# Relation-coefficient set-up moved and split, base fills reordered, padding tile left out of the indexed transfers

## The edit

The table `comp` is cleared and loaded in the check stage instead of the preparation, and `own_type` and the selection matrix `pick` are made there too, `pick` on ScalarE instead of VectorE and in the unused tail of `coef`. In the preparation GpSimd splits `comp` into three bf16 parts that add up to it, `onehot` is stored as bf16, and each f32 matmul of a chunk becomes three bf16 matmuls that accumulate. SyncE issues all weight and bias loads before the fills, and makes three fills there instead of nine (`FILLS_MIDDLE` 11 to 5), so that 44 instead of 38 are left for the relational pass, still four a step. Tile 391 of 0 to 391 holds padding only; its gathers and scatters are no longer issued in any pass, and the waits count without it.

```diff
+    LIVE = -(-E // P)
-    FILLS_MIDDLE = 11
+    FILLS_MIDDLE = 5
@@ check stage @@
+        pick = flat_coef[:, T * B - CHUNKS * GROUPS * R // 2:T * B].bitcast(BF16).rearrange(
+            "p (n g r) -> p n g r", g=GROUPS, r=R)
 def _(pool):
+    nc.gpsimd.memset(comp[:], 0.0).then_inc(s_pool, 1)
...
+    nc.gpsimd.iota(own_i[:], [[0, GROUPS], [1, R]], base=0, channel_multiplier=0).then_inc(s_pool, 1)
 def _(dve):
+    nc.vector.tensor_tensor(own[:], own_i[:], ident[:], ALU.mult).then_inc(s_own, 1)
+    dve.wait_ge(s_own, 1)
+    nc.vector.reduce_sum(own_type[:], own[:], AX.X).then_inc(s_own, 1)
 def _(act):
+    act.wait_ge(s_pool, COMP_CLEARED)
+    for g in range(GROUPS):
+        act.dma_start(comp[g * R:(g + 1) * R, g * B:(g + 1) * B], w_comp).then_inc(s_comp, DMA)
     act.wait_ge(s_set, ONES_SET)
     nc.scalar.activation(warm[:], ones[:, 0:1], ACT.Sqrt)
+    act.wait_ge(s_pool, IDENT_MADE)
+    nc.scalar.activation(pick, ident[:, 0:CHUNKS * GROUPS].rearrange("p (n g) -> p n g", g=GROUPS)
+                         .unsqueeze(3).to_broadcast([P, CHUNKS, GROUPS, R]), ACT.Copy)
     act.wait_ge(s_bias_row, DMA)
     nc.scalar.activation(fill_rows[:]...
@@ preparation @@
+            onehot = st.enter_context(nc.sbuf_tensor("onehot", [P, CHUNKS, ROW], BF16))
+            comp_parts = st.enter_context(nc.sbuf_tensor("comp_parts", [P, 3, GROUPS * B], BF16))
 def _(act):
-    act.wait_ge(s_iotas, 2)
-    nc.scalar.activation(own[:, 0, :], own_i[:], ACT.Copy).then_inc(s_cast, 1)
-    for g in range(GROUPS):
-        act.dma_start(comp[g * R:(g + 1) * R, g * B:(g + 1) * B], w_comp).then_inc(s_comp, DMA)
 def _(sp):
     sp.dma_start(w_basis[:], basis_w.rearrange("b i o -> i b o")).then_inc(s_w, DMA)
     sp.dma_start(hb_col[:], h_bias.unsqueeze(1)).then_inc(s_w, DMA)
-    for m in range(FILLS_EARLY, FILLS_MIDDLE):
-        wait_filled(sp, m - 2)
-        fill(sp, m)
...
     sp.dma_start(w_r[:], lin_r_w.rearrange("l i o -> i l o")).then_inc(s_w, DMA)
+    for m in range(FILLS_EARLY, FILLS_MIDDLE):
+        wait_filled(sp, m - 2)
+        fill(sp, m)
 def _(pool):
-    nc.gpsimd.iota(own_i[:], [[0, GROUPS], [1, R]], base=0, channel_multiplier=0).then_inc(s_iotas, 1)
+    pool.wait_ge(s_comp, GROUPS * DMA)
+    rests = (comp[:], comp_rest[:, 0, :], comp_rest[:, 1, :])
+    for k in range(3):
+        if k:
+            nc.gpsimd.tensor_tensor(rests[k], rests[k - 1], comp_parts[:, k - 1, :],
+                                    ALU.subtract).then_inc(s_split_comp, 1)
+            pool.wait_ge(s_split_comp, 2 * k)
+        nc.gpsimd.tensor_copy(comp_parts[:, k, :], rests[k]).then_inc(s_split_comp, 1)
+        pool.wait_ge(s_split_comp, 2 * k + 1)
 def _(dve):
-    nc.vector.tensor_copy(pick[:], ident[:, 0:CHUNKS * GROUPS]...
-    link(nc.vector.tensor_tensor(own[:, 1, :], own[:, 0, :], ident[:], ALU.mult))
-    link(nc.vector.reduce_sum(own_type[:], own[:, 1, :], AX.X))
 def coefs(n):
     for c in range(QUADS):
-        last = nc.tensor.matmul(coef_ps[n % 2][:, c * GROUPS * B:(c + 1) * GROUPS * B],
-                                onehot[:, n, c * P:(c + 1) * P], comp[:], start=True, stop=True)
+        for k in range(3):
+            last = nc.tensor.matmul(coef_ps[n % 2][:, c * GROUPS * B:(c + 1) * GROUPS * B],
+                                    onehot[:, n, c * P:(c + 1) * P], comp_parts[:, k, :],
+                                    start=(k == 0), stop=(k == 2))
@@ every pass: relational, node, both layers @@
+        def live(t):
+            return t < LIVE
+        def tiles_upto(m, ring, tiles):
+            return sum(min(tiles, LIVE - k * tiles) for k in range(m % ring, m + 1, ring))
-                            gather_x(m, j)
+                            if live(m * HALF + j):
+                                gather_x(m, j)
...
 def scatter(m, j):
+    if not live(t):
+        return
```

More of the change, by code:

```diff
@@ L87, in gnn_kernel @@
     GROUPS = P // R
+    assert T - 1 <= LIVE <= T and LIVE % HALF
     assert T % (4 * HALF) == 0 and BLOCKS == HALVES // 2 * WALK and BLOCKS % SLOTS >= 2
@@ L182, in gnn_kernel @@
         row_tables = (src_i[:], dst_i[:], typ_i)
+        CHUNKS = -(-ROWS // GROUPS)
+        flat_coef = coef[:].rearrange("p t b -> p (t b)")
+        pick = flat_coef[:, T * B - CHUNKS * GROUPS * R // 2:T * B].bitcast(BF16).rearrange(
+            "p (n g r) -> p n g r", g=GROUPS, r=R)
+        own_type = sb("own_type", [P, 1])
+        s_comp = sem("comp_loaded")
         warm = sb("warm", [P, 1])
@@ L193, in gnn_kernel @@
             pad = st.enter_context(nc.sbuf_tensor("pad", [1, 2, EP - E], I32))
+            own_i = st.enter_context(nc.sbuf_tensor("own_i", [P, P], I32))
+            own = st.enter_context(nc.sbuf_tensor("own", [P, P], F32))
             total = st.enter_context(nc.psum_tensor("total", [1, 1], F32))
@@ L196, in gnn_kernel @@
             COLUMNS_SET, TAILS_SET, ONES_SET, DOWNS_SET, PADS_SET = 3, 6, 7, 8, 10
-            s_id = sem("ident_zeroed_then_made")
+            s_pool = sem("comp_cleared_ident_made_own_listed_others_set")
+            COMP_CLEARED, IDENT_MADE, OWN_LISTED = 1, 3, 4
+            s_own = sem("own_type_steps")
             s_dst = sem("dst_loaded")
@@ L226, in _ @@
                 def _(pool):
-                    nc.gpsimd.memset(ident[:], 0.0).then_inc(s_id, 1)
-                    pool.wait_ge(s_id, 1)
+                    nc.gpsimd.memset(comp[:], 0.0).then_inc(s_pool, 1)
+                    nc.gpsimd.memset(ident[:], 0.0).then_inc(s_pool, 1)
+                    pool.wait_ge(s_pool, IDENT_MADE - 1)
                     nc.gpsimd.affine_select(out=ident[:], in_=ident[:], compare_op=ALU.not_equal, fill=1.0, base=0,
-                                            pattern=[[-1, P]], channel_multiplier=1).then_inc(s_id, 1)
-                    for a in (bias_rest, comp, ones_bf, zero_row):
-                        nc.gpsimd.memset(a[:], 1.0 if a is ones_bf else 0.0).then_inc(s_id, 1)
+                                            pattern=[[-1, P]], channel_multiplier=1).then_inc(s_pool, 1)
+                    nc.gpsimd.iota(own_i[:], [[0, GROUPS], [1, R]], base=0, channel_multiplier=0).then_inc(s_pool, 1)
+                    for a in (bias_rest, ones_bf, zero_row):
+                        nc.gpsimd.memset(a[:], 1.0 if a is ones_bf else 0.0).then_inc(s_pool, 1)
                 @block.vector
@@ L244, in _ @@
                     nc.vector.memset(pad[:, 1, :], NOWHERE).then_inc(s_set, 1)
+                    dve.wait_ge(s_pool, OWN_LISTED)
+                    nc.vector.tensor_tensor(own[:], own_i[:], ident[:], ALU.mult).then_inc(s_own, 1)
+                    dve.wait_ge(s_own, 1)
+                    nc.vector.reduce_sum(own_type[:], own[:], AX.X).then_inc(s_own, 1)
                     dve.wait_ge(s_set, DOWNS_SET)
@@ L396, in gnn_kernel, with tiles_in_all @@
         s_rel_gathered = [nc.alloc_semaphore(f"gathered{g}_rel") for g in range(X_RING)]
+        def live(t):
+            return t < LIVE
+        def tiles_upto(m, ring, tiles):
+            return sum(min(tiles, LIVE - k * tiles) for k in range(m % ring, m + 1, ring))
+        def tiles_in_all(slot, ring, tiles):
+            return sum(min(tiles, LIVE - k * tiles) for k in range(slot, T // tiles, ring))
         def gather_x(m, j):
@@ L426, in gnn_kernel @@
             QUADS = ROW // P
-            CHUNKS = -(-ROWS // GROUPS)
             typ_r = row("typ_r", BF16)
[L429 to L433, removed]
+            onehot = st.enter_context(nc.sbuf_tensor("onehot", [P, CHUNKS, ROW], BF16))
+            comp_parts = st.enter_context(nc.sbuf_tensor("comp_parts", [P, 3, GROUPS * B], BF16))
+            comp_rest = st.enter_context(nc.sbuf_tensor("comp_rest", [P, 2, GROUPS * B], F32))
             coef_ps = [st.enter_context(nc.psum_tensor(f"coef_ps{k}", [P, 512], F32)) for k in range(2)]
@@ L439, in gnn_kernel @@
             carry_ps, carry_back = carry_both[0:1, 0:P], carry_both[:, P:P + 1]
-            s_w, s_bias, s_comp = sem("weights_loaded"), sem("bias_loaded"), sem("comp_loaded")
+            s_w, s_bias, s_split_comp = sem("weights_loaded"), sem("bias_loaded"), sem("comp_split_steps")
             s_iotas, s_cast = sem("iotas_ready"), sem("casts")
-            s_made = sem("src_pick_kept_run_degree_made")
-            SRC, PICK, KEEP, RUN, DEGREE = 1, 2, 3, 4, 5
+            s_made = sem("src_kept_run_degree_made")
+            SRC, KEEP, RUN, DEGREE = 1, 2, 3, 4
             s_v = sem("row_steps")
@@ L465, in _ @@
                     nc.scalar.activation(index[:], index_i[:], ACT.Copy).then_inc(s_cast, 1)
-                    act.wait_ge(s_iotas, 2)
-                    nc.scalar.activation(own[:, 0, :], own_i[:], ACT.Copy).then_inc(s_cast, 1)
                     nc.scalar.activation(here[:], dst_i[:], ACT.Copy).then_inc(s_cast, 1)
-                    for g in range(GROUPS):
-                        act.dma_start(comp[g * R:(g + 1) * R, g * B:(g + 1) * B], w_comp).then_inc(s_comp, DMA)
```

(35 more changed lines are left out.)

## What the kernel has to compute

```python
edge_index = jnp.stack([src, dst])
h = relu(layernorm(x))
W = einsum('rb,bio->rio', w_comp, weight)          # w_comp 16 x 8, weight 8 x 128 x 128
msg = einsum('ni,rio->rno', h, W)[edge_type_16, src]
x = x + segment_sum(msg, dst, num_segments=100000) + h_bias
h = relu(layernorm(x))
h = leaky(h @ enc_w + enc_b)
for l in range(2):                                 # inv_deg = 1 / max(in-degree, 1)
    agg = segment_sum(h[src], dst, num_segments=100000) * inv_deg
    h = leaky(agg @ lin_l_w[l] + lin_l_b[l] + h @ lin_r_w[l])
x = x + h
```

## Where the time went without the edit

| | |
|---|---|
| median of 3 runs | 3290.53 us (3290.3 to 3303.92) |
| profiled execution, its own time | 3288.05 us |
| its span | 3286.1 us |
| TensorE busy | 2446.3 us (74%) |
| VectorE busy | 2876.7 us (88%) |
| ScalarE busy | 1934.8 us (59%) |
| GpSimd busy | 2406.3 us (73%) |
| mean granted TensorE clock | 0.914 of full speed |
| DMA | 963.86 MB, 293 GB/s over the span |

### One profiled run, no edit

The page is one execution under the profiler, slowest core; times in us unless marked ns, Lnnn a source line. Parts: engine busy times, 40 slices in busy tenths (PEclk is TensorE's granted clock), DMA queues, the critical chain, the costliest instruction groups (busy, mean ns, idle before and its releaser), DMA issues. The chain is left out here.

```text
span 3286.1 us, 50134 instructions
## 1 busy us (share of the span) xinstructions
PE 2446.3 (74%) x13961; PEld 1813.3 (55%) x13961; DVE 2876.7 (88%) x8392; ACT 1934.8 (59%) x4969; POOL 2406.3 (73%) x2414
## 2 busy tenths in 40 slices
PE   5999999999998788888888888577777736663000
PEld 3555555555555566666666666477777735552000
DVE  4999999999998899999999999689999968786667
ACT  3777777776776788888888888545555411110000
POOL 5777777777775677777777777677777778878770
PEclk8999999999999899999999999899999968776555
DMA  8989889986221999999999999499999889999999
GB/s 307 389 284 306 253 265 271 258 259 188 87 80 49 324 283 284 282 285 285 283 283 286 285 284 278 142 304 345 344 341 344 287 317 418 418 417 416 415 414 370
DMA packets 647436, 963.86 MB, mean 293 GB/s; under 512 B 76094, under 2 KB 417729, under 8 KB 635515
## 3 DMA queue, kind: packets, MB, share of 16 engines
q1 hardware_dynamic: 540192, 718.33, 64.8%
q0 software_dynamic: 85216, 193.31, 17.5%
q10 hardware_dynamic: 21748, 49.02, 3.8%
HBM read 504.94 MB, written 463.41 MB: 295 GB/s over the span
## 5 line engine op out<-in xcount | busy, mean ns | idle before, releaser
L1105 PE MATMUL y_ps_rel<-w_basis,ht_rel 128*128 128x512 f32 x1568 | 740.9, 595 | 4.0 <-DVE two_rel L923 4.0
L792 POOL DMA_INDIRECT agg<-rows_rel,put_c x392 | 387.4, 988 | 160.2 <-issue 96.1
L1384 ACT ACTIVATE h_node<-base_node,shift_node,rstd_node 128x128 f32<-128x128 f32 x1176 | 500.4, 483 | 1.6 <-DVE shift_node L1464 1.6
L1244 POOL DMA_INDIRECT base_and_means<-rows_node,odd_c x392 | 388.4, 991 | 146.3 <-issue 118.1
L1235 POOL DMA_INDIRECT term_node<-agg,src_c x392 | 393.2, 1003 | 122.3 <-issue 122.3
L1900 POOL DMA_INDIRECT gat_l<-base_and_means,src_c x392 | 383.3, 978 | 122.8 <-issue 118.6
L400 POOL DMA_INDIRECT gat_rel<-in_x_dram,src_c x392 | 381.1, 972 | 120.5 <-issue 103.4
L923 DVE SCALAR_TENSOR_TENSOR two_rel<-y_ps_rel,coef,two_rel 128x128 f32<-128x128 f32 x1568 | 437.6, 341 | 0.0
L1105 PEld LDWEIGHTS y_ps_rel<-w_basis,ht_rel 128*128 128x128 f32 x1568 | 268.5, 191 | 194.2 <-issue 148.5
L1117 PEld LDWEIGHTS sum_ps_rel<-same_rel,two_rel 128*128 128x128 f32 x1568 | 237.0, 191 | 187.8 <-issue 174.2
L1042 ACT ACTIVATE part_rel<-y_ps_rel,coef 128x128 f32<-128x128 f32 x784 | 243.2, 362 | 147.0 <-PE y_ps_rel L1105 147.0
(11 more groups left out here) (226 smaller groups left out, 6270.4 us busy)
## 6 DMA issues: line engine op xcount, KB each, us to landing
pairs_l<-base_and_means SPq DMA_DIRECT2D x112, 512.0 KB, 7.0
base_and_means<-zero_row SPq DMA_DIRECT2D x49, 1024.0 KB
means<-zero_row SPq DMA_DIRECT2D x49, 1024.0 KB
first_node<-in_x_dram SPq DMA_DIRECT2D x196, 256.0 KB, 3.9
term_node<-agg SPq DMA_DIRECT2D x196, 256.0 KB, 4.6
x<-base_node SPq DMA_DIRECT2D x196, 256.0 KB, 4.6
base_and_means<-done_node SPq DMA_DIRECT2D x196, 256.0 KB, 4.2
out_dram<-last_z_l SPq DMA_DIRECT2D x98, 512.0 KB, 9.3
```

The costliest lines, as they stand in the source:

```text
L792: nc.gpsimd.indirect_dma_start(agg, bass.IndirectOffsetOnAxis(ap=put_c[:, t:t + 1], axis=0), rows[:, m % KEPT, j, :], None).then_inc(s_sca ...
L1105: nc.tensor.matmul(y_ps[(q + j) % 2][:, c * 512:(c + 1) * 512], ht[:, q, j, :], w_basis[:, 4 * c:4 * c + 4, :], start=True, stop=True).the ...
L1244: nc.gpsimd.indirect_dma_start(pair.rearrange("n (k f) -> (n k) f", k=2), bass.IndirectOffsetOnAxis(ap=odd_c[:, t:t + 1], axis=0), rows[:, ...
L1384: last = nc.scalar.activation(h[:, n % 2, j * P:(j + 1) * P], base[:, n % SLOTS, j * P:(j + 1) * P], ACT.Relu, bias=shift[:, b % 2, c:c + ...
```

## Timing with the edit

The kernel needs nearly the same time, 0.4% more.

| | before | after |
|---|---|---|
| median | 3292.18 us (10 runs, 3290.3 to 3303.92) | 3306.99 us (10 runs, 3304.08 to 3310.42) |
| ratio | | 1.004, 95% interval 1.003 to 1.005 |
| profiled execution | 3288.05 us, span 3286.1 | 3307.09 us, span 3305.3 |

The change costs 14.8 us by the medians. The two profiled executions are 19 us apart, because the one of before was faster than all ten runs of its median; stretches are compared in the traces, totals by the medians.

The account below looks back on a forecast made before the run. The prediction took the preparation to be held by waits on its chain and the relational pass to be bound by compute. From 3290.5 us it took 7.5 us (earlier start) and 3 us (padding tile): 3280 us, between 3272 and 3290 us.

Parts of the forecast that it names:

- The gain foreseen in the preparation: First 55 us: with the table loaded a stage earlier, the relational pass starts some 7.5 us earlier, net.
- The preparation's chain: Preparation: waits of 9.19 us (TensorE, table) and 7.39 us (VectorE, carry) go; about 9.5 us off.
- a last weight load: End of the preparation: the stage ended on this load 1.5 us late; moving it ahead of the fills may give 1 us.
- The longer check: Check stage: eight table loads and `pick` add about 4 us on ScalarE; 3 us charged, since SyncE had slack.
- Three bf16 matmuls for one f32 matmul: Chunks of the preparation: three bf16 matmuls in place of one f32 matmul should cost about the same.
- an earlier start: Relational pass: bound by compute, so six more fills fit and the 7.5 us earlier start lasts to the end.
- the prediction's way to slower: Head of relational pass: six fills (27 us of transfer) collide with gathers and spills, giving about 3295 us; thought unlikely.
- The padding tile: End of each pass: one scatter saved, 1.27 us; over four passes, some of it hidden, 3 us taken.

## Afterwards

### Why the prediction was wrong

A gain of 10.5 us was foreseen and a loss of 14.8 us measured. The main cause of the loss is two side effects in passes that the change hardly edits, of 8.3 and 8.6 us, and a start of the relational pass that came 3.55 us later; the padding tile gave 5.4 us back. The gain foreseen in the preparation never reached the end.

- **The preparation's chain was taken for its end; this step failed first.** The prediction removed a wait of 9.19 us for the table and of 7.39 us for the carry, took 9.5 us off the chain, and had the relational pass start 7.5 us earlier. The waits did go, and more than that: the last coefficients were kept at 37.65 instead of 50.13 us, in spite of the longer check. But the stage ends when GpSimd has passed its list of 42 gathers of `x`, at its 31st in both traces, and the pass started at 59.04 instead of 55.49 us. (In one more trace of the preparation before, that of the kernel with the padding tile left out, the compute took longer and ended it, at 58.47 us.) With 28 gathers in the list, and the buffers where they were before, the stage ended at 41.45 instead of 59 us, and the kernel took 3277.93 instead of 3298.69 us. The prediction blamed a last weight load, because a wait of 1.5 us stood beside it, and passed over the row that outweighs it, 8.9 us of SyncE's wait for the others.
- **The longer check was sized right.** 3 us were charged and 2.84 came. They delay GpSimd's first gather (16.94 to 20.38 us), and with it the whole list.
- **Three bf16 matmuls for one f32 matmul "about the same" was off, without effect.** The first chunk took 0.80 instead of 1.97 us and the last ones 0.52 instead of 1.06 us, but the compute did not end the stage.
- **The fills did not collide, and an earlier start does last.** The relational pass runs 1008.3 us from its release to its last scatter (59.04 to 1067.32 us) against 1007.1 us to the scatter of the same tile before (55.49 to 1062.63 us), with six more fills in it. That was the prediction's way to slower, and it was not the one that came. The prediction was right that a shift at the start of this pass reaches the end: with the shorter list the pass started 17.5 us earlier and the kernel took 20.8 us less.
- **The padding tile was undersized.** 3 us were taken. Left out of the kernel before it gave 5.5 us (interval 1.6 to 8.9); put back into the kernel after, with its buffers moved back, it cost 5.3 us. Four passes at 1.27 us make 5.1 us, so little, if anything, was hidden.
- **Placement was missing.** One tile of 4 bytes a partition, kept for the whole program, moved all later buffers up by 32 bytes. That alone, in the kernel before, took it from 3291.7 to 3300.26 us; undone in the kernel after, it gave back 8.3 us. It is the final stage, where DMA is the limit: from 3050 to 3200 us it moved 414 to 415 GB/s with big buffers on multiples of 256 bytes, and 405 to 407 with all of them 32 bytes off. The Trainium skill, in "DMA: Bandwidth & Descriptors", section "How a descriptor splits into AXI transactions", says that a descriptor which doesn't start on a 256-byte boundary is cut so that bytes before its start are fetched unused and cost bus time. The direction of the measurement agrees; the runs show the rate and not the transactions. It can't be the whole account: from 2700 to 3000 us, with the same buffers 32 bytes off, the rate was 415 and 416 against 417 GB/s. Why the loss gathers from about 3000 us on is open.
- **GpSimd's speed was taken as given.** With the table split by five instructions on GpSimd, each gather of the layer pass took 957 ns, not 946; with the split on VectorE it took 946 again, and the kernel 3290.10 instead of 3298.69 us. In the layer pass GpSimd has no slack: 304.70 us busy and 313 gaps of 0.30 us before gathers fill 398.6 of 400 us. Over 391 gathers 11 ns are 4.3 us, and the gathers' stretch grew by 4.7 us (501.6 to 506.3). The rest goes with TensorE's clock: over 2200 to 2600 us the granted clock was 0.96 to 0.97 in all four kernels that split on GpSimd, and 0.98 to 1.00 in the four others. That slower gathers bring the clock down is argued, not shown.

The sum: 3.55 late start + 8.3 placement + 8.6 split - 5.4 tile = 15.1 us, against 14.8 measured. The split's share includes 0.85 us of the late start, since with it on VectorE the pass began at 58.19 instead of 59.04 us; without that the sum is 14.2. Its terms are good to a microsecond or so, for some are differences between medians of separate comparisons, in which before alone took 3290.69 to 3292.18 us. Taken each time against before, placement is 7.8 and the split 9.0 us. A second sum leaves both out: with the buffers moved back and the split on VectorE there remain 2.70 us of late start less 5.4 us of tile, which is 2.7 us below before, and 2.0 were measured.

What stays open is why the gathers slow down with those instructions (their work, or the place of the later ones in GpSimd's program, which moves with them), why the clock falls with them, and why the first gather waits until 20.4 us.

### What to carry to other kernels

Before crediting a shorter chain, ask what each engine still has to pass before the stage ends. Here a list of DMA issues on one engine, at 1.25 us each, ended a stage 20 us after the last compute, and a wait put down to "the others" is the place to look. Allocate small tiles that live for the whole program where they move nothing, or check that the start of the big DMA buffers is unchanged; in a stage limited by DMA 32 bytes cost 9.3 of 612.4 us (1.5%). Where GpSimd's indirect transfers pace a pass, compare the duration of one issue before and after each edit, even one far away.

### What the runs showed of the hardware

- With 64768 (a multiple of 256) as the first byte of the passes' buffers the final stage moved 414 to 415 GB/s from 3050 to 3200 us, and with 64800 it moved 405 (kernel before) and 407 (kernel after), with the same program otherwise. From 2700 to 3000 us the difference was 1 to 2 GB/s of 417. The relational pass, in which DMA has slack, changed by about 1 us (1009.6 against 1008.4 us from its release to its last scatter, with the unused tile alone).
- GpSimd's indirect gather in the layer pass took 946 ns in the median, and 957 once two subtractions and three casts had run on GpSimd in the preparation. The gathers of the relational pass went from 968 to 979 ns; its scatters did not change (987 ns).
- The other engines were let into the next stage while 12 of GpSimd's gathers were still to run: with 42 in the list the release came at the 31st, with 28 at the 17th. It reads as if GpSimd's sequencer passes its list that far ahead of the work.
- The eight f32 matmuls of a chunk took 1.81 us or 1.06 us at the same granted clock of 1.00. In one trace of this preparation they fell to 1.06 from 42.4 us on, in another they stayed at 1.81, and the last coefficients came at 50.13 and 58.02 us. No row shows what makes the difference.
